# Slot rows zeroed from another queue, and a loop over head pairs turned by six steps

**Profiler page.** How to read it: one execution, slowest core, us unless ns; L and a number is a source line. 1 busy time by engine, 2 the same in 40 slices (tenths; PEclk the granted TensorE clock), 3 DMA queues, 4 the chain that set the end, 5 groups by cost and what they waited for, 6 DMA issues and landing times.

```text
span 1168.9 us, 15230 instructions
## 1 busy us (share of the span) xinstructions
PE 936.1 (80%) x5250; PEld 890.3 (76%) x5250; DVE 733.1 (63%) x1397; ACT 459.5 (39%) x678; POOL 308.2 (26%) x201
## 2 busy tenths in 40 slices
PE   3896789989899899899526679699999974199970
PEld 3896788888788789788426579699999974199970
DVE  5776278889878888888425825654454526066633
ACT  2311366666657657566325602111010111166620
POOL 2035465526456445563312000000000002200004
PEclk9898899999999999999859979999999975599995
DMA  9966523543643543732893085462535312879987
GB/s 270 319 167 148 103 23 59 91 77 58 111 71 55 100 70 63 142 51 36 169 210 82 27 155 129 113 159 78 149 88 135 93 57 72 206 232 273 281 221 264
DMA packets 147431, 152.23 MB, mean 130 GB/s; under 512 B 72211, under 2 KB 125546, under 8 KB 146364
## 3 DMA queue, kind: packets, MB, share of 16 engines
q1 hardware_dynamic: 112889, 128.82, 42.4%
q0 software_dynamic: 28432, 14.05, 9.3%
q10 hardware_dynamic: 6067, 8.80, 3.2%
HBM read 97.16 MB, written 46.78 MB: 123 GB/s over the span
## 4 chain that ended last, share of the span: by engine, by line
PE 56%; DVE 15%; issue 9%; ACT 8%; DMA 6%; ACTq 2%; POOL 2%; SPq 1%; DVEq 0%; POOLq 0%
PE ps L1765 13%; PE ps L1767 12%; PE ps L1766 12%; PE ps L1150 6%; PE ps L1134 3%; PE ps L1135 3%; ACT Ph L789 3%; ACT Pf L811 2%; DVE Pl L1008 2%; ACTq L97 2%; DMA rows<-oE 1%; DVE Ph L1006 1%; POOL rows L1506 1%; PE ps L1399 1%; DMA rows<-XF,slots 1%
## 5 line engine op out<-in xcount | busy, mean ns | idle before, releaser
L361 POOL DMA_INDIRECT counts<-countc,idxu x157 | 273.4, 1742 | 321.8 <-DMA counts<-countc,idxu 238.5
L1008 DVE SCALAR_TENSOR_TENSOR Pl<-Pf,Ph 125x832 fp32r<-125x832 f32 (+1 forms) x180 | 184.4, 1026 | 74.1 <-ACT Ph L789 70.3
L811 ACT ACTIVATE Pf<-ps 125x832 f32<-125x832 f32 (+1 forms) x180 | 155.8, 867 | 181.4 <-PE ps L1135 137.8
L1150 PE MATMUL ps<-Ph,vsb 125*128 125x416 f32 (+1 forms) x360 | 132.3, 368 | 9.6 <-DVE Pl L1008 9.5
L1150 PE MATMUL ps<-Pl,vsb 125*128 125x416 f32 (+1 forms) x360 | 128.2, 356 | 0.0
L1506 POOL DMA_INDIRECT rows<-XF,slots x10 | 14.8, 1482 | 361.9 <-DVE slots L1621 359.1
L1134 PE MATMUL ps<-MA,KHA 128*125 128x416 f32 (+1 forms) x180 | 71.1, 395 | 44.2 <-ACT Pf L811 33.8
L1765 PE MATMUL ps<-XH,wqkH 128*128 128x416 f32 (+1 forms) x216 | 81.4, 377 | 19.9 <-DVE R L926 10.2
L1765 PE MATMUL ps<-wH,XH 128*125 128x384 f32 x240 | 85.1, 355 | 9.8 <-DVE OHL L953 5.8
L1150 PEld LDWEIGHTS ps<-Ph,vsb 125*128 125x128 f32 x360 | 69.3, 192 | 19.7 <-DVE Pl L1008 9.3
L1766 PE MATMUL ps<-wL,XH 128*125 128x384 f32 x240 | 83.8, 349 | 0.0
(11 more groups left out here) (236 smaller groups left out, 2176.5 us busy)
## 6 DMA issues: line engine op xcount, KB each, us to landing
Cs<-counts SPq DMA_DIRECT2D x20, 546.9 KB
w1s<-L_ffn_w SPq DMA_DIRECT2D x8, 1152.0 KB, 8.9
w2s<-L_ffn_w SPq DMA_DIRECT2D x8, 1152.0 KB, 6.6
odram<-OHL SPq DMA_DIRECT2D x12, 625.0 KB, 8.5
oS<-odram SPq DMA_DIRECT2D x10, 750.0 KB, 4.8
vdram<-VS SPq DMA_DIRECT2D x10, 672.0 KB
vsb<-vdram SPq DMA_DIRECT2D x12, 560.0 KB
kt<-keyd SPq DMA_DIRECT2D x5, 1280.0 KB, 6.1
```

The source lines that it names most:

```text
L361: pool.indirect_dma_start(out=counts, out_offset=bass.IndirectOffsetOnAxis(ap=idxu[:, c:c + 1], axis=0), in_=countc[:, c:c + 1], in_offset ...
L811: act.activation(Pf[:, i % RING, :, 0:w], ps[0:T, 2 * (i % 2):2 * (i % 2) + 2, 0:w], ACT.Square, bias=1.0).then_inc(sq_done, 1)
L1008: dve.scalar_tensor_tensor(out=p, in0=f, scalar=1.0, in1=h.bitcast(F32), op0=ALU.add, op1=ALU.subtract).then_inc(p_lo, 1)
L1150: ins = pe.matmul(ps[:, 4 + s % 2, 0:w], vsb[:, 2 * kp + t, a, :], part[:, m % RING, t, 0:w], start=(kp == 0 and t == 0 and part is Ph), s ...
```

**Old kernel.**

| | before |
|---|---|
| median of 3 runs | 1167.61 us |
| the profiled execution | 1170.61 us |
| its span | 1168.9 us |
| mean granted TensorE clock | 0.915 |
| PE busy | 936.1 us (80%) |
| DVE busy | 733.1 us (63%) |
| ACT busy | 459.5 us (39%) |
| HBM read, written | 97.16 MB, 46.78 MB |

**Computes.**

```python
xn = layernorm(x)                                   # x: 1250 x 768, f32
x = x + gnn(xn, edges) + mix(xn)                    # gnn: 20000 edges plus loops
x = x + ffn(layernorm(x))                           # 8 experts, capacity 195 each
# mix, for each of 12 heads of width 64:
A = (q * SCALE) @ k.T                               # 1250 x 1250
attn = (1 + A + A * A / 2) / rowsum(1 + A + A * A / 2)
out = attn @ v
# ffn: each token goes to a slot of its expert; slots without a token are zero rows
buf = zeros(E + 1, capacity, D).at[expert, rank].set(token)
```

**Change tried.** The 8.6 MB of zeros are written in two halves (`clear`) in the last but one pair, by SyncE's queue, from a zero vector of 6744 bytes in DRAM (`blank`) to `rows` in DRAM. That vector is stored near the start. `strip` and ScalarE's three DMAs are gone. The pair loop on ScalarE, VectorE and TensorE begins at step 6 of a pair: steps 0 to 5 of the first pair stand ahead of the loop, and steps 30 to 35 of a pair alternate with steps 0 to 5 of the next. The places of the other work in the step order move by some steps, and all three `quadratic` chunks use one PSUM bank in place of two.

```diff
-        END = STEPS + LAG + 3
-        QUAD_AT, TOTAL_AT, INVERSE_AT = (3, 5, 8), (11, 12, 13), 16
-        PROJ_AT, TURN_AT, GRAM_AT = (7, 13, 20, 24, 29), (24, 27, 30), 32
+        LEAD = 6
+        END = STEPS + LEAD
+        OFREE = 2
+        QUAD_AT, TOTAL_AT, INVERSE_AT = (4, 6, 8), (11, 12, 13), 16
+        PROJ_AT, TURN_AT, GRAM_AT = (7, 11, 15, 20, 25), (22, 25, 28), 31
+        OWN_AT = 1
-        READ_AT = (11, 16, 23, 27, 32)
-        OWN_READ_AT = 3
-        SECOND_AT = (1, 3, 6, 9, 13, 18)
-        FIRST_AT = (24, 25, 26, 28)
+        READ_AT = (10, 14, 18, 23, 28)
+        OWN_READ_AT = 4
+        SECOND_AT = (1, 3, 6, 9, 13, 17)
+        FIRST_AT = (19, 20, 21, 24)
...
-        PAIR_KEYS_AT = 5
-        COMPARE_AT = (6, 7, 7, 8, 10, 10, 11, 12, 13, 14, 15, 15, 16, 17, 17, 18, 20, 20, 21, 22)
-        PAIR_TARGETS_AT = 23
-        CLEAR_AT = 4
+        PAIR_KEYS_AT = 7
+        COMPARE_AT = (7, 8, 9, 9, 10, 11, 11, 12, 13, 13, 14, 15, 15, 16, 17, 17, 18, 19, 19, 20)
+        PAIR_TARGETS_AT = 21
...
+            sp.dma_start(blank.rearrange("(p d) -> p d", p=6), zeros[0:6, 0:BLANK // 6]).then_inc(r_zero, 16)
...
+            def clear(half):
+                n = (SLOTS + N) * D // (32 * BLANK)
+                sp.dma_start(rows.rearrange("r d -> (r d)").rearrange("(a b c) -> a b c", a=16, c=BLANK)[:, half * n:(half + 1) * n],
+                             blank.unsqueeze(0).unsqueeze(0).broadcast_to([16, n, BLANK])).then_inc(r_zero, 16)
             def turn(j, last, keyed):
                 second_half(1, 3 * j + 3)
+                if not last and not keyed:
+                    sp.wait_ge(r_zero, 16)
+                    clear(0)
...
                     load_v(j + 1, 0)
                     load_inverse(j)
+                    if not keyed:
+                        clear(1)
                     second_half(0, 3 * j + 6)
...
-                    if last and i == CLEAR_AT:
-                        act.wait_ge(padded, 2)
-                        act.dma_start(rows[0:SLOTS, :].rearrange("(p s) (h d) -> p (s h) d", p=120, h=2),
-                                      strip[0:120, :].unsqueeze(1).broadcast_to([120, 26, HALF])).then_inc(r_zero, 16)
-                        move(act, rows[SLOTS:, :].rearrange("(p s) (h d) -> p (s h) d", p=T, h=2),
-                             strip[0:T, :].unsqueeze(1).broadcast_to([T, 2 * NT, HALF]), r_zero)
...
-            def turn(j, last):
-                for i in range(END):
+            for i in range(LEAD):
+                at_step(i, 0, False, True)
+            def turn(j, last):
+                for i in range(LEAD, END):
+                    if i >= STEPS and not last:
+                        at_step(i - STEPS, j + 1, False)
+                    at_step(i, j, last)
```

More of the change, by code:

```diff
@@ L66 @@
 CAPP = CAP + 1
+BLANK = 1686
 CTILES = [(0, 105), (105, 90)]
@@ L100, in build @@
 def build(nc, x, src, dst, gnn_w, gnn_b, w_qkv, b_qkv, w_proj, b_proj, sw, sb_, w1, b1, w2, b2, out,
-          counts, keyd, vdram, odram, rows, x1d, invd):
+          counts, keyd, vdram, odram, rows, x1d, invd, blank):
     ctx = ExitStack()
@@ L180, in build @@
             ("VS", [T, 2, H, 2, HD], F32R), ("brow", [3 * PAIRS, P], F32)])
-        (K32, kt2, KHA, KLA, MA, gs, Q32, OUN, R32, rden, vsb, tmpo, Pf, Ph, Pl, k1, inv, invr, KHB, KLB, MB, OHL, eqp, kcur, ccur, strip) = region([
+        (K32, kt2, KHA, KLA, MA, gs, Q32, OUN, R32, rden, vsb, tmpo, Pf, Ph, Pl, k1, inv, invr, KHB, KLB, MB, OHL, eqp, kcur, ccur) = region([
             ("K32", [P, N], F32), ("kt2", [P, NT, 2, P], F32R),
@@ L191, in build @@
             ("KHB", [P, N], F32R), ("KLB", [P, N], F32R), ("MB", [P, N], F32R),
-            ("OHL", [P, 2, N], F32R), ("eqp", [P, 2, WINDOW * P], BF16), ("kcur", [P, EP], F32), ("ccur", [P, EP], F32),
-            ("strip", [P, HALF], F32)])
+            ("OHL", [P, 2, N], F32R), ("eqp", [P, 2, WINDOW * P], BF16), ("kcur", [P, EP], F32), ("ccur", [P, EP], F32)])
         KH, KL, MQ = (KHA, KHB), (KLA, KLB), (MA, MB)
@@ L290, in _ @@
             sp.dma_start(keyd[P:, :], keyB[:]).then_inc(key_out, 16)
+            sp.wait_ge(consts, 1)
+            sp.dma_start(blank.rearrange("(p d) -> p d", p=6), zeros[0:6, 0:BLANK // 6]).then_inc(r_zero, 16)
             for s_ in (1, 0):
@@ L640, in values_over @@
             eng.wait_ge(scattered, CLEARED)
-        PAIR_KEYS_AT = 5
-        COMPARE_AT = (6, 7, 7, 8, 10, 10, 11, 12, 13, 14, 15, 15, 16, 17, 17, 18, 20, 20, 21, 22)
-        PAIR_TARGETS_AT = 23
-        CLEAR_AT = 4
+            eng.wait_ge(r_zero, 16)
+        PAIR_KEYS_AT = 7
+        COMPARE_AT = (7, 8, 9, 9, 10, 11, 11, 12, 13, 13, 14, 15, 15, 16, 17, 17, 18, 19, 19, 20)
+        PAIR_TARGETS_AT = 21
         @block.sync
@@ L780, in _, with at_step @@
             hi_part(0, 0, 3)
-            def turn(j, last):
+            def at_step(i, j, last, first=False):
                 def round_weights(i):
@@ L786, in round_weights @@
                     act.wait_ge(sq_done, j * STEPS + (i + 1))
-                    if i >= RING:
+                    if i >= RING or not first:
                         act.wait_ge(pv_done, j * STEPS + (i - RING + 1))
@@ L795, in fold_out @@
                     act.wait_ge(pv_done, j * STEPS + (5 * s + 5))
-                    if s >= 2:
-                        act.wait_ge(oacc_done, 6 * j + (s - 1 + FREE))
+                    act.wait_ge(oacc_done, 6 * j + (s - 1 + OFREE))
                     act.activation(tmpo[:, s % 2, 0:w], ps[HD:P, 4 + s % 2, 0:w], ACT.Copy).then_inc(tmp_done, 1)
@@ new lines, in at_step @@
+                if i < STEPS:
+                    w = step(i)[4]
+                    act.wait_ge(sc_done, j * STEPS + (i + 1))
+                    if i >= RING or not first:
+                        act.wait_ge(p_lo, j * STEPS + (i - RING + 1))
+                    act.activation(Pf[:, i % RING, :, 0:w], ps[0:T, 2 * (i % 2):2 * (i % 2) + 2, 0:w],
+                                   ACT.Square, bias=1.0).then_inc(sq_done, 1)
+                if 1 <= i <= STEPS and HI_ON_ACT[i - 1]:
+                    round_weights(i - 1)
@@ new lines, in at_step @@
+                if i == OWN_READ_AT:
+                    read_kq(j, 5)
+                if i in SECOND_AT:
+                    hi_part(1, j, SECOND_AT.index(i))
+                if i in LATE_AT:
+                    hi_part(0, j, 4 + LATE_AT.index(i))
+                if i % 5 == 3 and i >= 8:
+                    fold_out(i // 5 - 1)
+                if i - 1 == INVERSE_AT:
+                    keep_inverse()
+                if last and i in NEXT_AT:
+                    if i == NEXT_AT[0]:
+                        act.wait_ge(wqk_lo, 2 * PAIRS + 1)
+                        act.wait_ge(wqk_in[0], 16 * (PAIRS + 1))
+                    hi_w3(act, 3 + NEXT_AT.index(i))
@@ new lines, in at_step @@
+                if not last:
+                    if i in WSPLIT_AT:
+                        s_ = WSPLIT_AT.index(i)
+                        split_w(j + (s_ + 1), s_)
+                    if i in READ_AT:
+                        g = READ_AT.index(i)
+                        if g == 0:
+                            act.wait_ge(k_lo[1], 3 * j + 3)
+                            act.wait_ge(bias_ready, j + 2)
+                        if g == 3:
+                            act.wait_ge(r_done, 3 * j + 3)
+                            act.wait_ge(q_lo[1], 3 * j + 3)
+                        read_kq(j + 1, g)
+                    if i - 1 in TURN_AT:
+                        if i - 1 == TURN_AT[0]:
+                            act.wait_ge(eq_over, j + 1)
+                        turn_k(j + 1, TURN_AT.index(i - 1))
+                    if i in FIRST_AT:
+                        hi_part(0, j + 1, FIRST_AT.index(i))
@@ L904, in _ @@
             pair_bias(0)
-            dve.sem_inc(oacc_done, FREE)
+            dve.sem_inc(oacc_done, OFREE)
             values_over(dve)
-            dve.memset(strip[:], 0.0).then_inc(padded, 1)
             before = Chain(dve, pair_order)
@@ L916, in _, with at_step @@
             lo_part(0, 0, 3)
-            BEFORE, PER_PAIR = before.n, 1 + 6 + 2 + 2 + 1 + EP // 2 + 4
-            def turn(j, last):
-                order = Chain(dve, pair_order, j * PER_PAIR + BEFORE)
+            PER_PAIR = 1 + 6 + 2 + 2 + 1 + EP // 2 + 4
+            def at_step(i, order, j, last, first=False):
                 def quadratic(c):
@@ L925, in quadratic @@
                     dve.wait_ge(gq_mm, 3 * j + (c + 1))
-                    dve.scalar_tensor_tensor(out=R32[:, c0:c0 + w], in0=ps[:, 6 + c % 2, 0:w], scalar=k1[:, 3:4],
+                    dve.scalar_tensor_tensor(out=R32[:, c0:c0 + w], in0=ps[:, 6, 0:w], scalar=k1[:, 3:4],
                                              in1=Q32[:, c0:c0 + w], op0=ALU.add, op1=ALU.mult).then_inc(r_done, 1)
@@ L946, in finish @@
                     bv = bcols[:, 2, at(j, 1)]
-                    dve.wait_ge(oacc_done, 6 * j + (4 + c + FREE))
```

(215 more changed lines are left out.)

2 lines of the change are left out of this document (1 added, 1 removed).

**Effect.** New time over old: 0.9952, so close to no change.

| | before | after |
|---|---|---|
| median of 9 runs | 1169.17 us | 1163.98 us |
| range | 1166.87 to 1172.84 | 1160.62 to 1169.62 |
| ratio after / before | | 0.9952 (95%: 0.9930 to 0.9974) |
| span of the profiled execution | 1168.9 us | 1163.5 us |
| mean granted TensorE clock | 0.915 | 0.913 |

The account below looks back on a forecast made before the run. The prediction took ScalarE's stall on the zero fill and TensorE's idle time at the pair turns as the costs: 1167.6 - 36 (stall and clock) - 17 (interleaving) + 2 (new fill) = 1117 us, range 1101 to 1136 us.

Parts of the forecast that it names:

- The stall on ScalarE's queue: Last pair: zero fill DMAs hold ScalarE's queue and TensorE's scores wait; removal gains 34 us, plus 2 us of clock: 36.
- its new place: Last but one pair: the fill on SyncE's queue, shared with K copies and value loads, was allowed 2 us of cost.
- The turned loop: Turn from pair to pair: interleaving fills some of TensorE's 5.7 us idle time, 3.5 us a turn, 17 us over five.
- it should just fit: Fill's second half, ahead of the next pair's K copies: takes 20 us, with some eight steps of 2.7 us before the need.
- The strongest way to the other side: Fill and pair turns: slower copies and a crowded head give 1187 us; slower by over 0.5% had chance 0.03.
- Its first half: SyncE's queue: DRAM to DRAM copies at half rate, both fill halves hold up K, inverses and values about 25 us each.
- its second half: Turn from pair to pair: the crowded head costs 1 us a turn instead of giving any, 5 us in the sum.

**Why the prediction was wrong: the turned loop cost 23 us where it was to give 17.**

The kernel went from 1169.17 to 1163.98 us; 1117 were forecast. **The stall on ScalarE's queue: right in mechanism and size.** The prediction took 36 us for the zero fill that held ScalarE's queue, and 2 us back for its new place. With the new fill alone, in the old loop, the kernel took 1133.34 us against 1167.01 for the kernel before in the same comparison, 34 us less.

**The turned loop: the step that failed.** The prediction took the idle time of TensorE at the turn from pair to pair, 5.7 us, and let interleaving fill 3.5 us of it, five times, for 17 us. With the turned loop alone (the fill left on ScalarE's queue) the kernel took 1190.17 us, 23 us *more*. That is the main cause of the outcome: 34 us gained by the fill, 23 us lost by the loop, and some 9 us on top where both meet (the two ratios multiply to 0.9873, the whole was 0.9952; that is the size of the last term). The cut is not clean: about 5 of the 23 us are the stall on ScalarE's queue itself, which grew from 36.9 to 41.7 us in the turned loop and is gone with the new fill. Measured with the new fill on both sides, the turned loop costs 30.6 us (1163.98 against 1133.34). This loss has two parts of about 15 us each.

*The queue's program order.* Steps 30 to 35 of a pair moved into steps 0 to 5 of the next, and with them the end of `finish`. SyncE's program has, in this order, the store of the output, a wait for it to land, the loads of values and weights, and the copy of the second head's K. Nothing in that order was changed, but all of it is now released later: the K copy is issued 39 us into the pair instead of 19, and the squares of step 15, whose scores need it, come at 48. In the changed kernel's trace TensorE waits for it 10.0 us in three pieces, and one turn grew to 92.8 us. The fill follows on the same queue: its second half was issued 66 us into its pair, where it was 50 us in the old loop, and the copy of the low part of the first head's K (KLA) behind it took 17.17 us to land instead of 3.3, of which TensorE waited 4.9. With the copies put ahead of the store the changed kernel took 1148.36 us, 15 us less, and both waits were gone, 14.9 us in all. The second half of the fill was then issued 60 us into its pair, still 10 us later than in the old loop, but the copy behind it was in time. This covers the place where both parts meet as well: the prediction had said of the fill's second half that "it should just fit", by counting steps to the need and not asking when its queue would get to it. It fitted in the old loop, not in the turned one as changed. On what lies behind the fill, the page "DMA: Bandwidth & Descriptors" of the Trainium skill (section "Queues, rings and completion order") says that each DMA engine takes the descriptors of a ring in their order, and the 17.17 us of a 312.5 KB copy issued 6 us after a 4215 KB one agree. Its section "Anatomy of one DMA — SWDGE (gpsimd) path" says that a wait for a semaphore is made by the issuing sequencer, not by the DMA engines; the 48.6 us that SyncE's queue waits in all for the output's stores (`odram`) agree: all that stands behind them in its program was issued after them. The wait was as long before, 46.3 us; what changed is how late in the pair it stands.

*Nothing to fill the gap with.* With the K copies mended the turned loop is still 15 us slower than the old one (1148.36 against 1133.34 us). A turn in which no copy is late takes 85.6 us against 82.6. The prediction saw VectorE busy 9.55 of 11 and 15.86 of 19 us at the turn and discounted the gain for it, by too little. The rows show 25.4 us of work in 30 us, in a fixed order in which VectorE waits for others. Put together, the work of both pairs runs on VectorE almost without a gap, 14.58 of 15.3 us. Part of its timeline in after, steps 2 to 5 (`R<-OUN` and the two `OHL<-` lines are `finish`, the last operations on a chunk of a pair's output; `R<-ps` reads the quadratic product):

```profile
411.93 0.29 DVE L917 TENSOR_TENSOR gs<-ps,gs 128x128 f32<-128x128 f32 x1
412.25 0.29 DVE L918 TENSOR_TENSOR gs<-gs,blocks 128x128 f32<-128x128 f32 x1
412.46 0.58 DVE L965 TENSOR_TENSOR R<-OUN,rden 128x416 f32<-128x416 f32 x1
413.08 0.44 DVE L968 TENSOR_SCALAR OHL<-R,bcols 128x416 fp32r<-128x416 f32 x1
413.56 0.65 DVE L969 SCALAR_TENSOR_TENSOR OHL<-R,bcols,OHL 128x416 fp32r<-128x416 f32 x1
...
417.59 0.58 DVE L955 TENSOR_TENSOR OUN<-ps,tmpo 64x416 f32<-64x416 f32 x1
418.20 0.65 DVE L942 SCALAR_TENSOR_TENSOR R<-ps,k,Q 128x418 f32<-128x418 f32 x1
```

and TensorE's second quadratic product waits for that last line:

```profile
412.60 0.97 PE L1127 MATMUL ps<-Q,gs 128*128 128x418 f32 x2 [0.79 <-DVE gs L918]
418.91 1.73 PE L1127 MATMUL ps<-Q,gs 128*128 128x416 f32 x2 [2.29 <-DVE R L942]
419.81 1.18 PE L1158 MATMUL ps<-MA,KHA 128*125 128x416 f32 x1
```

The product issued at 412.6 us has its result read at 418.2 only: a chunk of `finish` of the last pair, the weights of two steps, a part of K and a fold of the output stand before it. The idle time was thus exchanged: 7.3 us a turn before (82.4 less 75.10 busy, of a turn taken from its step 0), 8.8 us after. The turn has another 1.8 us of TensorE busy time for the same work, since after the 2.29 us gap the matmuls ran at the clock's lower level for a while (a pair of products took 1.73 us instead of 0.97; the granted clock was 0.89 in the stretch, between the levels of 1.2 and 2.4 GHz). With the K copies ahead of the store and the finish cut to one operation of three (the bias of the values and the low part of the output left out), VectorE had 2.80 us less work a turn, the turn fell from 85.64 to 83.52 us and the clock was back at 1.00; the whole kernel fell by 7 us, to 1141.45. That is half of the remaining 15 us, got by leaving work out. The rest has not been taken apart: the Gram matrix's chain and the new step places are candidates (TensorE's waits for `kt` and R remain), and no run changed these alone. The single PSUM bank of the quadratic form was an evident suspect, with 19.9 us of TensorE's waits at its products. Two banks did not win them back: with two banks and the K copies ahead of the store the kernel took 1155.30 us, 5 to 7 us more than with one, as the waits moved to the first projection of the next pair. With two banks and the copies left late it took 1154.13 us, 10 us less than the changed kernel. That gain stands in the pairs with late copies, and why these came sooner is not shown.

**The strongest way to the other side, as named,** was a fill that holds up K by 25 us a half, and a head that costs 1 us a turn. Its first half has the right mechanism for one copy and is far too large (4.9 us of wait in place of 50 us); of its second half the sign was right, and the cost was larger: 3 us a turn where no copy is late, and 6.4 us a turn as changed (25.6 over the four pairs in the middle). Its sum, 1187 us, missed by 23 us.

**What to carry to other kernels.**

When a loop is turned so that a tail runs inside the next head, list for every queue and engine what stands behind the tail's last result in its own program: a store and its wait, moved by five steps, drag every load behind them along, though no line of them was edited. Idle time of one engine at a turn is worth filling only if the engine that releases it has slack in the same microseconds; here a VectorE that was 83 to 87% busy in a fixed order had too little. And time two independent changes apart: this one was 34 us of gain, 23 us of loss and 9 us where they met, and the sum looked like a small success.

**What the runs showed of the hardware that was not expected.**

- ScalarE's queue took the first zero fill in 1.05 us and was held 16.7 and 20.9 us by the two behind it (18.5 and 22.9 us with the turned loop). The same bytes in two DMAs of 6744-byte pieces were issued by SyncE's queue in 1.72 and 0.63 us.
- A gap of 2.29 us of TensorE was followed by matmuls at the lower clock level, while gaps of 0.8 to 1.8 us in the same turn, and one of 2.1 us in the same turn of before, were not. The turn with 2.80 us less VectorE work had 1.00 granted throughout. The turn with the gap had 1.5 to 1.8 us more of TensorE's busy time than those without (76.90 us, against 75.36 and 75.10), so the wait cost nearly its own length again.
- The fill from DRAM to DRAM moved at about the rate of the old one from the on-chip tile. All traffic of the core together was 243 GB/s in 523 to 551 us and 224 in 551 to 576, beside 243 in 584 to 605 us and 216 in 590 to 610 us before.
